# A two-layer gated attention and mixture-of-experts kernel: ten shared expert tiles instead of four ahead of the routed ones, the second layer's routing placed between them

### What is the reference?

```python
x = x + tanh(g_xattn[0]) * L0_xattn(layernorm(x), ctx)     # 16 heads, 77 context rows
x = x + tanh(g_ffn[0])   * L0_ffn(layernorm(x))            # 8 experts, top 2, gelu, width 1024
x = x + tanh(g_xattn[1]) * L1_xattn(layernorm(x), ctx)     # argmax row of the context per token
x = x + tanh(g_ffn[1])   * L1_ffn(layernorm(x))

def L1_ffn(x):                                             # 2048 tokens
    logits = x @ gate_w.T                                  # 8 experts
    topk_w, topk_i = top_k(softmax(logits), 2); topk_w /= sum(topk_w)
    combine = sum(one_hot(topk_i, 8) * topk_w[..., None], axis=1)
    eo = (silu(x @ w_gate[e]) * (x @ w_up[e])) @ w_down[e] # width 352, for each expert e
    out = sum_e combine[:, e] * eo[e]
    so = (silu(x @ sw_gate) * (x @ sw_up)) @ sw_down       # shared expert, every token
    return out + sigmoid(x @ shared_gate_w) * so
```

### Which lines change?

Second layer: the order of the tiles becomes 10 shared, 39 routed, 6 shared. The last steps of the attention's pipeline leave its loop and are done between the first three shared tiles. The router is cut into stages which VectorE does between the shared tiles: the choices of tiles 0 to 11 (pick), those of tiles 12 to 15, the totals, the slots, the one-hot tiles, the places, the shares, the list of experts. TensorE's counting matmuls stand ahead of shared tile 4 and invert within tile 8, where they stood ahead of all tiles and within tile 2. ScalarE copies the transposed hidden tile (keep_ht, two operations) in place of VectorE (three). Combining takes three tiles a step from step LATE + 1, where it took two from LATE + 2.

Both layers: choices are made in two parts; one-hot choices and the triangle are bf16; the counting matmuls are bf16; the slot arithmetic has fewer operations, rounding by adding and subtracting a large constant. The logits of a batch of four tiles are made one step earlier in the attention.

The core of the diff:

```diff
-EARLY = 4
+EARLY = 10
+MAGIC = 1.5 * 2.0 ** 30
...
-        R_M = take(GE).rearrange("p (g e) -> p g e", g=NG)
+        R_M = take(GE // 2, BF16).rearrange("p (g e) -> p g e", g=NG)
...
-                if 2 <= t < EARLY + 2:
+                if 2 <= t < 6:
                     load_shared(sp, t - 2)
+            for i in range(4, EARLY):
+                load_shared(sp, i)
             store_shares(sp, 1)
...
+        def totals_at(L):
+
+            return (PS[:, 7, 0:GE], PS[:, 7, GE:2 * GE]) if L else (PS[:, 4, 0:GE], PS[:, 5, 0:GE])
+
+        def route_bank(b):
+
+            return 7 if b == NBATCH - 1 else 4 + (3 * (4 * b + 6) + 1) % 2
...
+            if L == 0:
+                weigh()
+                factor()
+            return keep_turned, normalise, keep_logits_t, keep_logits, weigh, factor
...
+            def keep_ht(i):
+                act.wait_ge(e["h_t"], i + 1)
+                reach(act, e["yt_ready"], i - 1)
+                nc.scalar.activation(FS["HT"][:, i % 2, 0:2], PS[:, 4, 0:2 * P].rearrange("p (c q) -> p c q", c=2),
+                                     ACT.Copy)
+                w = C1[2][1]
+                nc.scalar.activation(FS["HT"][0:w, i % 2, 2], PS[0:w, 4, 2 * P:3 * P],
+                                     ACT.Copy).then_inc(e["ht_copied"], 1)
...
+                if i == 0:
+                    keep_turned(NT + 1)
+                    normalise(NT - 2)
+                if i == 1:
+                    keep_ht(0)
+                    keep_turned(NT + 2)
+                    normalise(NT - 1)
+                if i == 2:
+                    keep_turned(NT + 3)
+                if i >= 2:
+                    keep_ht(i - 1)
+                if i == 2:
+                    keep_logits_t(NBATCH - 1)
+                if i + 1 < n:
                     keep_xt(i + 1)
+                if i == 2:
+                    keep_logits(NBATCH - 1)
+                if i == 4:
+                    weigh()
+                if i == 6:
+                    factor()
+            keep_ht(n - 1)
...
+            def pick(t0, t1, b):
+
+                n = t1 - t0
+                wide = lambda ap: ap[:, :, None].to_broadcast([P, n, NE])
+                dve.wait_ge(U["lg_set"], L * NBATCH + b)
+                dve.wait_ge(U["r_consts"], 1)
...
+                for c in range(TOPK):
+                    src = lg[:, t0:t1] if c == 0 else d_
+                    top = wgt[:, c, t0:t1]
...
+            def sum_up():
+
+                dve.wait_ge(r["totals"], 1)
+                b0, b1 = totals_at(L)
+                scan = R_b.rearrange("p (e g) -> p e g", e=NE)
+                own.done(nc.vector.tensor_tensor_scan(R_b, R_rs, b1, 0.0, ALU.mult, ALU.add))
+                up = R_c[:, 64:64 + NE]
+                own.done(nc.vector.tensor_scalar(up, scan[:, :, NG - 1], 0.5 * P - 0.5, MAGIC, ALU.add, ALU.add))
+                own.done(nc.vector.tensor_scalar(R_z[:, 1:NE + 1], up, -MAGIC, None, ALU.add))
+                own.done(nc.vector.tensor_tensor_scan(ends, R_1[:, 0:NE + 1], R_z, 0.0, ALU.mult, ALU.add))
+                own.done(nc.vector.tensor_tensor(R_a.rearrange("p (g e) -> p g e", g=NG),
+                                                 b0.rearrange("p (g e) -> p g e", g=NG),
+                                                 R_b.rearrange("p (e g) -> p g e", e=NE), ALU.add))
+
+            def find_slots():
+
+                ge = R_a.rearrange("p (g e) -> p g e", g=NG)
+                own.done(nc.vector.tensor_tensor(ge, ge, ends[:, None, 0:NE].to_broadcast([P, NG, NE]), ALU.add))
+                own.done(nc.vector.tensor_tensor(ge, ge, R_M, ALU.mult))
+                own.done(nc.vector.tensor_reduce(slot, ge, AX.X, ALU.add))
+                own.done(nc.vector.tensor_scalar(high, slot, 0.5 - 0.5 * P, MAGIC, ALU.add, ALU.add))
+                own.done(nc.vector.tensor_scalar(high, high, -MAGIC, None, ALU.add))
+                nc.vector.tensor_tensor(place, slot, high, ALU.subtract).then_inc(r["routed"], 1)
...
-            for i in range(n):
-                if i:
-                    keep_ht(i - 1)
+            multiply(0)
+            add_attended(NT - 1)
+            shared_gates(0, NT - 4)
+            pick(0, NT - 4, NBATCH - 1)
+            for i in range(1, n):
                 multiply(i)
-                if i:
-                    keep_y(i - 1)
-                if i < 2:
-                    places(dve, 1, 2 * i)
-                    places(dve, 1, 2 * i + 1)
+                keep_y(i - 1)
                 if i == 2:
+                    pick(NT - 4, NT, NBATCH)
+                if i == 3:
+                    sum_up()
+                if i == 4:
+                    find_slots()
+                if i == 5:
+                    one_hot_tiles()
+                if i == 6:
+                    places(dve, 1, 0)
+                    places(dve, 1, 1)
+                if i == 7:
+                    places(dve, 1, 2)
+                    places(dve, 1, 3)
+                    set_shares()
+                if i == 8:
+                    know_experts()
                     know_rows(dve, 1, own)
-                for t in (2 * (i - LATE) - 4, 2 * (i - LATE) - 3):
+                if i == EARLY:
+                    shared_gates(NT - 4, NT)
+                for t in range(3 * (i - LATE) - 3, 3 * (i - LATE)):
                     if 0 <= t < NT:
                         combine(t)
-            keep_ht(n - 1)
             keep_y(n - 1)
+            for t in range(3 * (n - 1 - LATE), NT):
+                combine(t)
 
         @block.vector
         def _(dve):
             own = Chain(dve, U["dve_own"])
             dve_attention(dve, 0, own)
-
-            dve_router(dve, 0, own)
+            pick, sum_up, find_slots, one_hot_tiles, know_experts, _, set_shares = dve_router(dve, 0, own)
+            pick(0, NT - 4, NBATCH - 1)
+            pick(NT - 4, NT, NBATCH)
+            sum_up()
+            find_slots()
+            one_hot_tiles()
+            for part in range(4):
+                places(dve, 0, part)
+            know_experts()
...
+            def count_up():
+
+                pe.wait_ge(r["onehot"], 2 * TOPK)
+                pe.wait_ge(U["lg_set"], (L + 1) * NBATCH)
+                b0, b1 = totals_at(L)
+                nc.tensor.matmul(b0, R_ub, R_M.rearrange("p g e -> p (g e)"), start=True, stop=True)
+                nc.tensor.matmul(b1, onesb[:], R_M.rearrange("p g e -> p e g"), start=True,
+                                 stop=True).then_inc(r["totals"], 1)
...
             turn(0)
             for i in range(n):
                 ex = expert(i)
+                if i == 2:
+                    turn_row(NT - 1)
+                if i == 4:
+                    count_up()
                 pe.wait_ge(e["xt_copied"], i + 1)
                 up(i, 0, ex)
+                if i == 0:
+                    turn_o(NT - 1)
+                    turn_row(NT - 3)
                 if i:
                     turn_hidden(i - 1)
+                if i == 1:
+                    turn_row(NT - 2)
+                if i == 2:
+                    route(NBATCH - 1)
                 up(i, 1, ex)
-                if i == 2:
+                if i == 0:
+                    project(NT - 1)
+                if i == 8:
                     invert(pe, 1)
                 if i + 1 < n:
                     turn(i + 1)
                 if i:
                     down(i - 1, expert(i - 1))
+                if i == 2:
+                    route_back(NBATCH - 1)
...
```

More of the change, by code:

```diff
@@ L261, in program @@
              for L in range(2)]
-        R = [sems("onehot totals exp_in exp_out routed places_set tiles_set inverse_ready "
+        R = [sems("onehot totals exp_in exp_out routed places_set tiles_set "
                   "rows_known shares_set "
@@ L567, in _ @@
                                              pattern=[[1, P]], channel_multiplier=-1))
+            nc.gpsimd.memset(R_z[:, 0:1], 0.0)
+            nc.gpsimd.tensor_scalar(R_ub, R_u, -1.0, None, ALU.add)
             rs = R_rs.rearrange("p (e g) -> p e g", e=NE)
@@ L656, in normalise, with keep_logits_t, keep_logits @@
                                      scale=RSTD[:, t % 4:t % 4 + 1]).then_inc(a["ln2_done"], 1)
[L658 to L667, removed]
+            def keep_logits_t(b):
+                act.wait_ge(U["lt_ready"], L * NBATCH + b + 1)
+                nc.scalar.activation(LGT, PS[:, route_bank(b), 0:P], ACT.Copy).then_inc(U["lt_copied"], 1)
+            def keep_logits(b):
+                act.wait_ge(U["lg_ready"], L * NBATCH + b + 1)
+                back = PS[:, route_bank(b), 0:P].rearrange("p (g e) -> p g e", g=4)
+                if L and b < NBATCH - 1:
+                    nc.scalar.activation(wgt[:, 2, 4 * b:4 * b + 4], back[:, :, NE], ACT.Exp, scale=-1.0)
+                nc.scalar.activation(LG[:, 4 * b:4 * b + 4, 0:NW[L]], back[:, :, 0:NW[L]],
+                                     ACT.Copy).then_inc(U["lg_set"], 1)
```

(167 more changed lines are left out.)

58 lines of the change are left out of this document (23 added, 35 removed).

### What did one profiled run look like?

How to read it: one execution, slowest core, us unless ns; L and a number is a source line. 1 busy time by engine, 2 the same in 40 slices (tenths; PEclk the granted TensorE clock), 3 DMA queues, 4 the chain that set the end, 5 groups by cost and what they waited for, 6 DMA issues and landing times.

```text
span 900.1 us, 16310 instructions
## 1 busy us (share of the span) xinstructions
PE 810.3 (90%) x5503; PEld 691.1 (77%) x5504; DVE 388.8 (43%) x1153; ACT 306.3 (34%) x764; POOL 388.8 (43%) x474
## 2 busy tenths in 40 slices
PE   5889997379999999999997889998289999999998
PEld 4678885269999999999985878887157777777765
DVE  4568873811111111111114588775553343343465
ACT  2346664023333333333332336665111122122111
POOL 3411111067777777777733101111016666676100
PEclk9989998579999999999997989999589999999999
DMA  7900202087777777777737900100001212222262
GB/s 240 289 1 25 71 25 71 1 259 197 203 204 203 200 197 195 194 196 197 197 79 236 303 1 25 43 26 24 7 10 51 65 61 65 64 63 74 82 207 74
DMA packets 60145, 106.26 MB, mean 118 GB/s; under 512 B 9357, under 2 KB 49840, under 8 KB 55096
## 3 DMA queue, kind: packets, MB, share of 16 engines
q0 software_dynamic: 21216, 66.51, 27.5%
q1 hardware_dynamic: 38151, 38.81, 13.3%
q10 hardware_dynamic: 720, 0.17, 0.1%
HBM read 86.82 MB, written 18.64 MB: 117 GB/s over the span
## 4 chain that ended last, share of the span: by engine, by line
PE 86%; DVE 7%; DMA 2%; issue 2%; ACT 1%; POOL 0%; ACTq 0%; DVEq 0%; SPq 0%; POOLq 0%
PE PS L1442 15%; PE PS L1451 15%; PE PS L1514 14%; PE PS L1533 8%; PE PS L1306 7%; PE PS L1290 5%; PE PS L1326 4%; PE PS L1265 3%; PE PS L1216 3%; PE PS L1524 2%; PE PS L1193 2%; PE PS L1505 1%; PE PS L1431 1%; DMA W<-in_L_xattn_b_proj_dram 1%; PE PS L1336 1%
## 5 line engine op out<-in xcount | busy, mean ns | idle before, releaser
L1514 PE MATMUL PS<-W 128*128 (+1 forms) x440 | 152.0, 469 | 8.8 <-ACT W L718 8.8
L1442 PEld LDWEIGHTS PS<-arena,W 128*128 128x128 f32 x1248 | 146.8, 193 | 4.8 <-ACT arena L692 2.9
L1442 PE MATMUL PS<-arena,W 128*128 128x128 f32 x1248 | 147.3, 277 | 2.3 <-ACT arena L692 2.3
L704 ACT ACTIVATE arena<-PS,arena 128x128 f32<-128x128 f32 x312 | 88.8, 368 | 177.2 <-PE PS L1442 176.6
L1451 PE MATMUL PS<-W,arena 128*128 x624 | 141.2, 379 | 0.7 <-DVE arena L1072 0.7
L1451 PEld LDWEIGHTS PS<-W,arena 128*128 128x128 f32 x624 | 116.0, 191 | 15.2 <-issue 1.1
L1072 DVE TENSOR_TENSOR arena<-PS,AW 128x256 f32<-128x256 f32 x39 | 16.5, 424 | 240.2 <-PE PS L1451 240.2
L410 POOL TENSOR_SCALAR small<-small 128x1 f32<-128x1 f32 (+1 forms) x48 | 10.5, 219 | 236.6 <-DVE small L908 191.9
L1514 PEld LDWEIGHTS PS<-W 128*128 128x128 f32 x440 | 80.6, 194 | 37.4 <-ACT W L718 9.6
L436 POOL DMA_INDIRECT share<-shares,row_of x78 | 73.6, 944 | 23.8 <-issue 23.8
L1533 PE MATMUL PS<-W 128*128 (+1 forms) x330 | 81.4, 382 | 0.9 <-DVE W L1109 0.8
(11 more groups left out here) (213 smaller groups left out, 1117.9 us busy)
## 6 DMA issues: line engine op xcount, KB each, us to landing
W<-in_L_ffn_w_dram SPq DMA_DIRECT2D x8, 1024.0 KB, 12.2
rows<-XN SPq DMA_DIRECT2D x32, 128.0 KB, 1.7
arena<-parts SPq DMA_DIRECT2D x16, 256.0 KB, 3.6
W<-in_L_ffn_w_gate_dram SPq DMA_DIRECT2D x8, 352.0 KB, 8.0
W<-in_L_ffn_w_up_dram SPq DMA_DIRECT2D x8, 352.0 KB, 8.2
X<-in_x_dram SPq DMA_DIRECT2D x4, 512.0 KB, 9.8
sums<-X SPq DMA_DIRECT2D x2, 1024.0 KB, 4.5
X<-sums SPq DMA_DIRECT2D x4, 512.0 KB, 5.3
```

Source lines behind the costliest of these rows:

```text
L704: last = nc.scalar.activation(FB["HT"][:, u, 4 * s + c], PS[:, 2 * u + s, c * P:(c + 1) * P], ACT.Gelu, bias=BC[:, u, 4 * s + c:4 * s + c ...
L1442: last = nc.tensor.matmul(PS[:, 2 * u + s, c * P:(c + 1) * P], W1S[:, q, k, (4 * s + c) * P:(4 * s + c + 1) * P], FB["XT"][:, u, k], start ...
L1514: last = nc.tensor.matmul(PS[:, 2 * u + s, 0:F1], FS["XT"][:, u, k], W1a[:, bass.ds(ex * WG1 + (s * KC + k) * F1, F1)], start=k == 0, stop ...
```

### What were the times without the change?

| | us |
|---|---|
| median of 3 runs | 900.04 |
| lowest, highest | 899.99, 903.15 |
| the profiled execution's own time | 902.11 |
| its span in the trace | 900.1 |

### Faster or slower?

New time over old: 0.9717, so faster.

| | before | after |
|---|---|---|
| median, us | 900.06 (4 runs) | 875.77 (4 runs) |
| lowest, highest | 899.99, 903.15 | 872.11, 877.69 |
| ratio, 95% interval | | 0.9717, 0.9678 to 0.9757 |
| the profiled execution's span | 900.1 | 874.7 |
| last scores matmuls of the second attention begin at | 614.29 | 611.58 |

What follows compares the result with a forecast made beforehand. The prediction took a chain through VectorE to bound the kernel where the change acts, and PE to bound the routed tiles. Its terms: 900.0 - 26 - 4 + 2 = 872 us, range 865 to 880.

Steps and rivals of the forecast that it cites:

- filling the second layer's gap (-26): Second expert layer: shared tiles fill the gap, so the eleventh tile begins near 676 instead of 702.2, 26 us gained.
- a shorter router in the first layer (-4): First layer: bf16 counting matmuls, last choices of 4 tiles instead of 16, fewer copies; an estimated 4 us less.
- a give-back at the end (+2): Last six shared tiles, covering the combining of sixteen: VectorE and loads of parts may hold PE up, 2 us lost.
- its position: Second expert layer: the eleventh tile was to begin near 676 us, against about 702.2 before.
- The first ten tiles were priced at 50 us from 626 on: Second layer: ten shared tiles, with attention remainder, counting, invert and waits, from near 626 to near 672; then the gather wait.
- The wait itself, estimated at 4 us: Second layer, before the eleventh tile: the wait for the first gather stays, an estimated 4 us.
- the feared 0.6 us for each of 55 tiles (905 us in all): Strongest way to a slower kernel: ScalarE's hidden copy late in every step, 33 us, making 905 us; chance of slower 0.03.
- 24 were forecast: Second layer to the end: the 26 us gain less the 2 us given back.
- the forecast 28: Whole kernel: the gain from 900.0 to the predicted 872 us.

### Why was the prediction right, and which of its terms were off?

The prediction was 872 us, from 900 by filling the second layer's gap (-26), a shorter router in the first layer (-4) and a give-back at the end (+2). Measured: 875.8 us, in the range of 865 to 880. Its mechanism held; its sizes missed by up to 3 us each, and partly against each other.

**The main cause is the overlap**: TensorE works on shared tiles while VectorE routes. With the last attention steps and the second layer's routing finished ahead of the first tile, and everything else as changed, the kernel took 896.4 us; from the last scores of the second attention to the end it took 283.3 us, against 263.1 us with overlap and 285.8 us before. So 20.1 of the 22.7 us gained in this stretch are the overlap. The kernel before with nothing changed but the order, ten shared tiles first, took 903.3 us, no gain.

**What the overlap saves is mostly waiting, and partly the clock.** TensorE's waits from the attention's end to 680 us fell from 22.0 to 5.6 us, by 16.4. With 28 useless matmuls put into the old gap the granted clock was 1.00 instead of 0.67 at the first tiles, eight up matmuls took 2.63 us instead of 5.06, and the stretch was 5.5 us shorter. 16.4 and 5.5 make 21.9 of the 22.7 us, though they come from different kernels and nothing shows that they simply add. The clock was near the lower of its two levels (1.2 of 2.4 GHz) where the engine mostly idled: granted 0.52 with 8.14 of 24 us busy. The Trainium skill, page "TensorE: Matmul & The Clock Gate", section "What's actually happening", says: "the default state is throttled, and activity releases the throttle". By that rule, the trace agrees: the clock went from 0.52 to 0.86 over 626 to 650 us when only fill matmuls were added (and is 0.86 too when the window is moved by the 4.5 us that this run came later).

**The gain of 26 us in the second layer was too large; that its position came true is luck.** The prediction put the eleventh tile of the second expert layer, the first whose rows are gathered in the changed kernel, at 676 us, and it began at 676.14, against 702.03 before. But 2.7 us of that had been gained ahead of the last scores, which belongs to other terms. From the last scores, the eleventh tile came 87.7 us later before and 64.6 after: 23.2 us. The first ten tiles were priced at 50 us from 626 on; they took 52.6 and began 2.4 us earlier (623.57 to 676.14), and the two errors cancelled. The prediction called the fifth tile of the kernel before (index 4) a shared one; it is the first routed one, which changes nothing in the count. About 1.5 us of the miss lies behind the wait for the gather, where the clock fell again:

```profile
673.10 0.69 PE L1604 MATMUL PS<-ident,W 128*128 128x128 f32 x2 [4.21 <-DMA W<-rows,row_of]
673.59 2.77 PE L1632 MATMUL PS<-W 128*128 128x256 f32 x6
...
679.19 1.46 PE L1632 MATMUL PS<-W 128*128 128x256 f32 x6
```

The wait itself, estimated at 4 us, was 4.21. The down product after it took 2.77 us instead of 1.46. The rest of the miss was not split.

**The first layer's 4 us were 3.7.** From the last logits matmuls to the first gathered tile took 31.1 us before (154.97 to 186.04) and 27.4 after (157.95 to 185.35). Of that, 1.1 us lie ahead of the counting matmuls (6.2 against 5.2 us) and 2.6 us behind them (24.9 against 22.2). With the first layer's early choices alone held back until the last logits, 3.6 us of VectorE work, the kernel took 880.0 us, 4.2 more, and this stretch 31.1 us.

**The 2 us given back at the end were 0.5.** From the eleventh tile to the end: 198.1 us before, 198.6 after. The chain that ended last did change hands in its last 25 us: 18.2 us of it are loads of the parts that are combined, where it was TensorE before.

```profile
by line: DMA arena<-parts 72.6%; DVE X L1207 17.3%; DVE X L1190 1.6%; issue 1.3%; DVEq L1204 0.1%
```

**ScalarE's copy of the hidden tile fits, as said, but it was undersold.** A routed tile takes 4.21 us before and after, so the feared 0.6 us for each of 55 tiles (905 us in all) did not come. The prediction treated the copy as a risk only. With it back on VectorE the changed kernel took 893.2 us, and TensorE waited for it in ten places: 5.7 us beside the router's stages and 7.7 us beside the combines of the last tiles. So it carries a part of the overlap, and still more it is what lets six shared tiles cover the combining: the kernel before with only the new order, its copy on VectorE, waited 7.9 us there.

**The clock of the first attention took some 3.5 us from the profiled gain, outside the change.** Behind the last scores the change gained 22.7 us, where 24 were forecast, and ahead of them 2.7 us, where 4 were. In 56 to 68 us, in the first attention, the granted clock was 0.95 in the profile of before and 0.61 in that of after (the last column but two; ahead of it stand window, length, and busy time with number of instructions of PE, PEld, DVE, ACT and POOL):

```profile
56.00:68.00 12.00, 11.75 (x113) 10.66 (x112) 8.87 (x25) 7.07 (x16) 1.06 (x3) 0.95 0.00 1
```

```profile
56.00:68.00 12.00, 12.00 (x78) 11.46 (x76) 5.17 (x14) 4.93 (x10) 0.00 (x0) 0.61 0.00 0
```

Kernels with the very instructions of before up to there showed both: 0.93 (order alone) and 0.58 and 0.61 (the two with fills). So did those with the instructions of the changed kernel: 0.94 with the copy back on VectorE, 0.62 without overlap and with the first layer's early choices held back. It cost the changed kernel about 3.5 us: the first scores were 0.9 us ahead of before's (48.37 against 49.30), the first transposes of an attention output 2.6 us behind (63.44 against 60.81). The run of the changed kernel with the copy back on VectorE, whose code is the same up to there, reached the first layer's last logits at 153.84 us, the changed kernel at 157.95. The prediction had no term for it. The lowest runs of the two kernels are 27.9 us apart, near the forecast 28, but only the profiled runs show their pattern, so how much of the 3.8 us between forecast and median it explains stays open.

One gain was not priced. A step of the second attention's pipeline, from the scores of one tile to those of the next, took 5.82 us instead of 5.94, and the last eleven steps together 1.2 us less. In the changed kernel the transposes of the normalised row follow the first ones, where TensorE had paused before; that this is the cause is read from the traces and was not tried alone.

### What carries over to other kernels?

When a serial chain on one engine leaves another idle, look for work of the next stage that doesn't need the chain's result, and price the fill from the position of the first dependent tile, counted from a common point in the two traces. An order that merely puts such work first gains nothing while the chain still stands ahead of it. Before putting long stages on an engine, take off it every short operation that the busy engine waits for each round: a copy of 0.68 us left behind router stages and combines cost 16 us here.

### What did the runs show of the hardware?

The clock in the first attention (44 to 70 us) comes in two patterns in the same instructions. In all eight traces TensorE had waited 3.0 us for VectorE until 42.1 to 43.4 us, and from 44 to 56 us its granted clock was 0.78 to 0.82; from 56 to 68 us it was 0.93 to 0.95 in three traces and 0.58 to 0.62 in five. The like averages of the first 12 us hide two courses. First two windows of before, then the same two of after:

```profile
44.00:46.00 2.00, 2.00 (x6) 1.62 (x5) 0.00 (x0) 0.00 (x0) 2.00 (x2) 0.50 0.00 0
58.00:60.00 2.00, 2.00 (x28) 1.79 (x28) 0.68 (x2) 0.46 (x1) 0.00 (x0) 1.00 0.00 0
```

```profile
44.00:46.00 2.00, 2.00 (x11) 1.76 (x10) 0.00 (x0) 0.81 (x2) 2.00 (x2) 1.00 0.00 0
58.00:60.00 2.00, 2.00 (x11) 2.00 (x11) 0.00 (x0) 0.00 (x0) 0.00 (x0) 0.50 0.00 0
```

In before the clock fell once behind the wait of 3.0 us and was full again by 48 us, and fell once more, from 54 to 57 us, behind shorter waits. In after it stayed full until 50 us, fell behind the same shorter waits and lay at 0.50 from 52 to 64 us, where the engine was busy 11.99 of 12 us. One trace (46 fill matmuls) has both low stretches. The long low stretch costs some 3.5 us. The Trainium skill, page "TensorE: Matmul & The Clock Gate", section "What's actually happening", says of the window in which activity is watched that "it doesn't reset when your kernel starts". That would fit two patterns of the same program; no run here varied it.

Useless work keeps the clock up, but has little slack: with 46 fill matmuls in the old gap the stretch from the last scores took 283.7 us, with 28 it took 280.3, against 285.8 without, each at a clock of 1.00 where the first tiles begin. In the medians the 28 gave 3.1 us and the 46 gave nothing (905.3 us).
